# The shifted normalised input: chunks 2 to 7 of each layer copied by SBUF transfers instead of computed by VectorE and GpSimd

**Profiler page.** How to read it: one execution, slowest core, us unless ns; L and a number is a source line. 1 busy time by engine, 2 the same in 40 slices (tenths; PEclk the granted TensorE clock), 3 DMA queues, 4 the chain that set the end, 5 groups by cost and what they waited for, 6 DMA issues and landing times.

```text
span 333.6 us, 8486 instructions; the slowest of 8 cores (332.0 to 333.6 us)
## 1 busy us (share of the span) xinstructions
PE 311.4 (93%) x3638; PEld 199.9 (60%) x3638; DVE 204.1 (61%) x400; ACT 158.1 (47%) x279; POOL 97.4 (29%) x133
## 2 busy tenths in 40 slices
PE   8399999988989999879997999999999999999996
PEld 3299998976878997366675343334533335434443
DVE  2740626057988937878510952995899699840355
ACT  1156169789666877636626003500386500485100
POOL 1250155125411414866300005000450185540000
PEclk9879999999999999989999999999999999999999
DMA  7999000004100000600342000550006400034233
GB/s 171 294 288 247 22 2 2 2 2 179 75 1 4 2 4 2 164 2 3 90 103 48 2 0 2 126 136 0 2 17 147 100 0 2 3 84 113 67 126 128
DMA packets 8391, 23.02 MB, mean 69 GB/s; under 512 B 1406, under 2 KB 2942, under 8 KB 7710
## 3 DMA queue, kind: packets, MB, share of 16 engines
q1 hardware_dynamic: 8306, 22.35, 25.1%
q0 software_dynamic: 48, 0.13, 0.1%
HBM read 11.94 MB, written 2.10 MB: 42 GB/s over the span
## 4 chain that ended last, share of the span: by engine, by line
PE 73%; DVE 9%; ACT 7%; DMA 4%; issue 2%; POOL 2%; SPq 1%; POOLq 0%
PE ps L630 38%; PE ps L509 9%; PE ps L645 6%; PE ps L550 5%; ACT arena L864 4%; DMA arena<-q_toeplitz 3%; DVE arena L1136 2%; PE ps L768 2%; PE ps L517 2%; PE ps L486 2%; PE ps L472 2%; ACT arena L869 1%; PE ps L568 1%; PE ps L619 1%; DVE small L1121 1%
## 5 line engine op out<-in xcount | busy, mean ns | idle before, releaser
L630 PE MATMUL ps<-arena,late 128*32 128x512 f32 (+3 forms) x840 | 84.2, 556 | 0.2
L630 PEld LDWEIGHTS ps<-arena,late 128*32 128x32 f32 x840 | 33.3, 108 | 49.3 <-issue 46.8
L1111 DVE TENSOR_TENSOR arena<-ps,arena 64x256 f32<-64x256 f32 x64 | 27.1, 423 | 28.2 <-ACT arena L864 27.7
L630 PE MATMUL ps<-arena,l3w 128*32 128x512 f32 (+3 forms) x432 | 41.7, 546 | 0.2 <-DVE arena L1089 0.2
L851 ACT ACTIVATE arena<-ps 112x512 f32<-112x512 f32 (+2 forms) x56 | 31.9, 594 | 18.9 <-PE ps L509 9.5
L846 ACT ACTIVATE arena<-xs,small 128x512 f32<-128x512 f32 (+2 forms) x27 | 18.1, 755 | 45.2 <-DVE small L1079 45.2
L509 PE MATMUL ps<-data,arena 128*112 128x128 f32 (+1 forms) x320 | 36.3, 274 | 0.2 <-DVE arena L1174 0.2
L509 PEld LDWEIGHTS ps<-data,arena 128*112 128x112 f32 (+1 forms) x320 | 35.2, 172 | 1.7 <-issue 1.6
L550 PE MATMUL ps<-arena,tk 112*64 112x128 f32 (+3 forms) x320 | 31.6, 253 | 2.0 <-ACT arena L869 1.9
L630 PEld LDWEIGHTS ps<-arena,l3w 128*32 128x32 f32 x432 | 19.4, 108 | 22.9 <-issue 22.3
L864 ACT ACTIVATE arena<-ps 32x512 f32<-32x512 f32 (+1 forms) x48 | 28.2, 587 | 8.3 <-PE ps L550 7.3
(11 more groups left out here) (136 smaller groups left out, 450.5 us busy)
## 6 DMA issues: line engine op xcount, KB each, us to landing
arena<-arena SPq DMA_DIRECT2D x48, 132.0 KB, 2.4
xs<-x_rows SPq DMA_DIRECT2D x1, 2048.0 KB, 8.6
arena<-arena SPq DMA_DIRECT2D x16, 119.0 KB, 2.3
arena<-k_toeplitz SPq DMA_DIRECT2D x1, 1568.0 KB, 17.2
xs<-x_bands SPq DMA_DIRECT2D x3, 512.0 KB, 7.2
out<-xs SPq DMA_DIRECT2D x3, 512.0 KB, 2.7
late<-late_weights SPq DMA_DIRECT2D x1, 1376.0 KB, 26.7
tv<-v_table SPq DMA_DIRECT2D x1, 896.0 KB
```

Source lines behind the costliest of these rows:

```text
L630: last = nc.tensor.matmul(ps[C * r:C * (r + 1), n if bank is None else bank, W * q.start:W * q.stop], w[:, r, dx, :], buf[:, q0 + q.start: ...
L1111: last = nc.vector.tensor_tensor(part, bank[NF * s:NF * (s + 1)], part, ALU.mult)
```

**Starting point.**

- median of 3 executions: 335.46 us (335.16 to 335.96)
- profiled execution: its time, its span: 335.39 us, 333.6 us
- granted TensorE clock, mean over the span, all cores: 0.985
- TensorE matmul busy: 311.4 us, 93% of the span
- VectorE busy: 204.1 us, 61%
- ScalarE busy: 158.1 us, 47%
- GpSimd busy: 97.4 us, 29%
- chain that ended last, by engine: PE 73%, DVE 9%, ACT 7%, DMA 4%, issue 2%, POOL 2%
- steps of normalising, L846 ACT / L1089 DVE / L1417 POOL, 27 each: 18.1 / 21.4 / 22.8 us busy
- shift copies of 132 KB (48), issue to landing: 2.4 us

**Computes.**

```python
x = x + L0(_gn(x))   # 1x1 and depthwise convs, 8x8 FFT product, layer norm
x = x + L1(_gn(x))   # conv3x3 -> gelu -> conv3x3 -> dct, times a gate: relu(conv3x3) -> 1x1 -> sigmoid; conv3x3
x = x + L2(_gn(x))   # conv3x3 -> bn -> prelu -> conv3x3 -> bn, plus x and a Haar edge term
x = x + L3(_gn(x))   # conv3x3 -> bn -> relu -> conv3x3 -> bn, plus x, relu
```

**Change tried.** From chunk 2 (`HYB = 2`) on, `nin[1]` is written by transfers from `nin[0]`, two for each chunk (one for each half of the partitions), issued by SyncE as ScalarE finishes the chunk. VectorE and GpSimd do their first three steps only (chunks 0 and 1). TensorE waits, for chunk n from 2 on, for the copies of chunks n and n + 1. The Haar term of layer 2 on VectorE waits for the copy of its chunk.

```diff
@@ -307,6 +310,15 @@
         def shifted_copy(stage, n):
 
             return hid_land[n % HID_SEMS], 32 * (CH // HID_SEMS * stage + n // HID_SEMS + 1)
+
+        def nin_copy(l, n):
+
+            m = (CH - HYB) * (l - 1) + n - HYB
+            return nin_land[m % HID_SEMS], 32 * (m // HID_SEMS + 1)
+
+        def by_engines(l, n):
+
+            return (HYB + 1) * (l - 1) + min(n, HYB - 1) + 2
 
         def inner(ap, n, shift=0, p0=0, p1=P):
 
@@ -415,6 +427,18 @@
             sp.dma_start(region(LATE, N_LATE_CONST), late_const_in).then_inc(late_land, 16)
             sp.dma_start(raw.rearrange("p e n -> p (e n)"), experts_in).then_inc(exp_land, 16)
 
+            def shift_inputs(l):
+
+                for n in range(HYB, CH):
+                    land, done = nin_copy(l, n)
+                    if done > 32:
+                        sp.wait_ge(land, done - 32)
+                    sp.wait_ge(nin_a, normalized(l, n))
+                    q0, q1 = QC * n, QC * (n + 1)
+                    low = q0 + (n == HYB)
+                    sp.dma_start(nin[1][0:64, low:q1], nin[0][0:64, low:q1]).then_inc(land, 16)
+                    sp.dma_start(nin[1][64:P, q0 + 1:q1 + 1], nin[0][64:P, q0:q1]).then_inc(land, 16)
+
             def shift_rows(stage, bufs, ready):
 
 
@@ -429,10 +453,13 @@
                     sp.dma_start(shifted[64:P, q0 + 1:q1 + 1], aligned[64:P, q0:q1]).then_inc(land, 16)
 
             sp.wait_ge(pads, 1)
+            shift_inputs(1)
             shift_rows(0, feat, gelu_a)
             sp.wait_ge(hid_pads, 1)
             shift_rows(1, hid, gated_a)
+            shift_inputs(2)
             shift_rows(2, hid, prelu_a)
+            shift_inputs(3)
             shift_rows(3, hid, l3_a)
 
             for n0, n1 in STORES:
@@ -649,8 +676,10 @@
 
             def wait_nin(l, n):
                 pe.wait_ge(nin_a, normalized(l, n))
-                pe.wait_ge(nin_l, normalized(l, n))
-                pe.wait_ge(nin_u, normalized(l, n))
+                pe.wait_ge(nin_l, by_engines(l, n))
+                pe.wait_ge(nin_u, by_engines(l, n))
+                for m in range(n, min(n + 2, CH)) if n >= HYB else ():
+                    pe.wait_ge(*nin_copy(l, m))
 
             def in_parts(l):
 
@@ -998,8 +1027,8 @@
                                      scale=bn_s[:, 0:1]).then_inc(l2_h, 1)
                 if n == 0:
                     act.wait_ge(x_scale, 1)
-                act.wait_ge(nin_l, normalized(2, n))
-                act.wait_ge(nin_u, normalized(2, n))
+                act.wait_ge(nin_l, by_engines(2, n))
+                act.wait_ge(nin_u, by_engines(2, n))
                 nc.scalar.activation(chunk(xq, n), chunk(xq, n), ACT.Identity, bias=x_bias, scale=x_gain).then_inc(x_nin, 1)
             for e in range(4):
                 act.wait_ge(edge_full, e + 1)
@@ -1084,7 +1113,7 @@
                 if l == 1:
 
                     dve.wait_ge(x0_add, 2 * LB)
-                for step in range(CH + 1):
+                for step in range(HYB + 1):
                     q0, q1 = rows_of(step)
                     nc.vector.tensor_scalar(nin[1][64:P, q0 + 1:q1 + 1, LEFT:LEFT + W], xq[64:P, q0:q1, :], rstd[64:P, :],
                                             nmr[64:P, :], ALU.mult, ALU.add).then_inc(nin_u, 1)
@@ -1323,8 +1352,10 @@
             for n in range(CH):
 
                 dve.wait_ge(nin_a, normalized(2, n))
-                dve.wait_ge(nin_l, normalized(2, n))
-                dve.wait_ge(nin_u, normalized(2, n))
+                dve.wait_ge(nin_l, by_engines(2, n))
+                dve.wait_ge(nin_u, by_engines(2, n))
+                if n >= HYB:
+                    dve.wait_ge(*nin_copy(2, n))
                 for to, src in zip(haar, nin):
                     q0, q1 = QC * n, QC * (n + 1) if n < CH - 1 else to.shape[1]
                     last = nc.vector.scalar_tensor_tensor(to[:, q0:q1, :], src[:, q0:q1, LEFT:LEFT + W:2], k("haar"),
@@ -1411,9 +1442,9 @@
                 if l == 1:
 
                     pool.wait_ge(x0_add, 2 * LB)
-                for step in range(CH + 1):
+                for step in range(HYB + 1):
                     q0, q1 = rows_of(step)
-                    q0, q1 = q0 + (step > 0), min(q1 + 1, NQ)
+                    q0, q1 = q0 + (step > 0), q1 + 1
                     nc.gpsimd.tensor_scalar(nin[1][0:64, q0:q1, LEFT:LEFT + W], xq[0:64, q0:q1, :], rstd[0:64, :],
                                             nmr[0:64, :], ALU.mult, ALU.add).then_inc(nin_l, 1)
```

More of the change, by code:

```diff
@@ L115 @@
 HID_SEMS = 4
+HYB = 2
 RAW_PARTS = (0, CH // 4), (CH // 4, CH // 2), (CH // 2, 3 * CH // 4), (3 * CH // 4, CH - 1), (CH - 1, CH)
@@ L285, in build @@
         hid_land = [sem("hid_land%d" % n) for n in range(HID_SEMS)]
+        nin_land = [sem("nin_land%d" % n) for n in range(HID_SEMS)]
         l2a_full, haar_ready, l2_h, l2_neg, prelu_a, edge_full, etmp_ev, etmp_pad, x_scale, x_nin, edge_near, x_pre, l2b_full = (
```

**Predicted.** The prediction took TensorE to bound the kernel where the change acts; hidden steps gave nothing, and three entry stalls of about 0.6 us made 335.46 + 1.8 = 337.3 us, range 336.2 to 339.0.

**Effect.** Slower: a run takes 1.0% more time than it did.

The changed kernel took 339.12 us (median of 4, 338.53 to 339.30) where the kernel before, in the same runs, took 335.65 us (335.16 to 335.96). The ratio is 1.0104, with a 95% interval of 1.0089 to 1.0119: slower by 3.5 us. The forecast was 337.3 us, range 336.2 to 339.0: the right direction, and a loss half the size of the real one. All of these executions ran at the chip's faster pace; of those in the experiments, two of the kernel before and two of the kernel with four more issues fell into its slower state, and the ratios leave them out.

The account below looks back on a forecast made before the run.

Parts of the forecast that it names:

- The removed steps were hidden, their removal gives nothing.: Layers 1 to 3: six of nine VectorE and GpSimd steps go; layer 2's nine took 7.60 us beside TensorE's 20.92, no gain.
- Chunk 2 needs a chain of ScalarE, four issues and a landing, because it reads the first row of chunk 3.: Layer 2 entry: copies land at 245.3 or 245.8 us, TensorE asks at 244.8, so it stalls 0.5 to 1.0 us.
- Later chunks never stall.: First convolution, chunks after chunk 2: copies come every 1.1 us against 2.6 us of TensorE work, so no stall.
- Three stalls of about 0.6 us make 1.8 us.: Entries of layers 1 to 3, same order in each: one TensorE stall of about 0.6 us per layer, 1.8 us added.

**Why the forecast had the right cause and too small a loss.**

The change makes VectorE and GpSimd normalise two chunks of the shifted input instead of eight in each of three layers, and copies the rest by transfers. It cost 3.5 us (335.65 to 339.12 us). The main cause is shown: at the entry of each layer TensorE finishes the two computed chunks and waits for a transfer, 0.70 us in layer 2 of the slowest core (the "0.70 <-DMA arena<-arena" of its row). With the same transfers added to the kernel before and no computing engine waiting for them the kernel was as fast as before (ratio 0.9999, interval 0.9989 to 1.0010); with the changed kernel's transfers kept and only the half of a copy waited for that the chunk reads, so that the wait ends one issue earlier, 2.6 of the 3.5 us came back.

**"The removed steps were hidden, their removal gives nothing."** Right. VectorE and GpSimd worked 16 us less each. With the copies only from chunk 3 on, where five ninths of the steps are still gone, layers 2 and 3 took 49.11 and 44.44 us against 49.09 and 44.41 before, neither gain nor harm.

**"Chunk 2 needs a chain of ScalarE, four issues and a landing, because it reads the first row of chunk 3."** Right as a chain; these are layer 2's times on the slowest core. Relative to ScalarE's start I had chunk 2 done at 2.54 us; it was 2.52. I had the fourth issue at 4.24; it began at 4.37. I had the landing 2.31 us later, or 2.8 under load; it took 2.39. TensorE started 0.14 after it, which I had left out.

The Trainium skill, "DMA: Bandwidth & Descriptors", section "Anatomy of one DMA — SWDGE (gpsimd) path", puts a transfer at about 2.0 us fixed, mostly the confirmation that the last byte has landed, plus bytes over 436 GB/s. It states this fit for transfers issued by GpSimd; my estimate from it for 132 KB is 2.3 us, and the traces agree for most of SyncE's, with 2.3 to 2.4 us; single ones took up to 4.5 us.

The Trainium skill, "Perfetto Trace Analysis", section "DMA Instruction — HWDGE (DVE, Sync)", says that the profiled window of such an issue ends when the sequencer is free, not when the data has moved. The trace agrees: issues of about 0.6 us, landings about 2.4 us after their start. A queue row that looks idle can still have the transfer that everyone waits for.

**"Later chunks never stall."** Right in all three layers: each has one hole on a copied chunk, at the first one. The margin is thin all the same. With the copies only from chunk 3 on, the first copied chunk is asked for 2.6 us later, and TensorE still waited for it in layer 1 on six of eight cores, 0.77 us on the slowest, where the copy took 4.35 us to land.

**"Three stalls of about 0.6 us make 1.8 us."** This is the step that failed: the term was mis-sized. The layers lost 1.15, 0.92 and 1.19 us, 3.26 us as means of the cores. The cores that lost least lost 0.8 us in each layer, 2.4 us together, so about 0.6 us of the error is the plain wait and about 1 us is what came on top on some of the cores, the slowest above all (estimates from the layer times). Three things are in the difference:

- The idle time was 0.70 us, near the middle of the 0.5 to 1.0 that I had worked out; I had summed with 0.6, near its lower end, and without the 0.14 us between landing and first matmul.
- A wait costs more than its idle time. The two chunks before it take 5.39 us and not 5.2, probably as the last matmuls run out with none behind them. Layer 2's first convolution, from its first matmul to the next convolution, took 21.81 us against 20.92: 0.9 us for a hole of 0.70. Where only the needed half was waited for, the hole was 0.02 us on one core and layer 2 still took 0.2 us longer than before.
- Issues of this queue are not all 0.6 us long. Some take 1 to 2.2 us, before the change as well (the kernel before has two to four of 1 us or more in each core from layer 1 on), but then they cost nothing that the layer times show. The change put three issues in a row on the path at each entry. Layer 3's second one took 1.63 us on one core, which lost 1.7 us there. One core had a 2.13 us issue ahead of the last hidden copies of layer 1; TensorE's wait there was 2.31 us instead of 1.9, its clock fell to a mean of 0.79 over 8 us, and this core lost 2.9 us in layer 1. The metric takes the slowest core, so such events enter it nearly undiluted.

That long issues are part of the loss is read from the traces; no run removed them alone. Adding four issues ahead to shift them did not move them (ratio 1.0106 against 1.0104), so a count of issues is not their cause. In the traces each of the 259 issues of 1 us or more, over seven kernels, overlaps a 16 KB transfer of kind `instruction` on queue q8, the loading of the engines' programs by its name, and 330 of 4862 short ones do. That makes these loads the likely cause, but it stays open, as no run changed them. It was not tried whether another queue has long issues.

**What to carry to other kernels.**

Replacing hidden work of an engine by a transfer trades throughput that was free for latency that may not be: normalise, issue, issue, issue and landing took 6.8 us here, so work out when the consumer asks for the first copied piece and leave it a margin of about two microseconds: most copies landed in 2.4 us, but a slow one in 4.35, and a margin of about 1.2 us (my estimate: 4.35 less 2.4 and the 0.77 us still waited) was too thin for it. This kernel also moved 0.48 MB of kind `instruction` while it ran, and the long issues and slow copies stand beside these transfers, so an awaited chain of issues can meet one. Count each issue that stands in a row ahead of the awaited one, and let the consumer wait only for the half that it reads; this one change of a wait was worth 2.6 us here. Where the consumer is TensorE, treat a stall of 2 to 3 us as dearer than itself, as its clock may fall behind it.

**What the runs showed of the hardware.**

- 36 more transfers of 132 KB, 4.9 MB in stretches that ran at up to 150 to 200 GB/s, beside TensorE, ScalarE and VectorE at work, cost nothing measurable (ratio 0.9999). ScalarE's nine steps took 6.04 us in the kernel before and in the changed one.
- An issue on SyncE's queue takes 0.46 to 0.49 us when the queue has been quiet and 0.54 to 0.60 us in a row of them; single ones take 1 to 2.3 us. Some stand at nearly the same place in the sequence on all cores (the 90th or 91st from layer 1 on, in the changed kernel and again with four more issues ahead of layer 1); others, as the second or third of layer 3, on some cores only.
- Each of the 259 issues of 1 us or more, in the traces of seven kernels, overlaps a 16 KB transfer of kind `instruction` on queue q8; 330 of the 4862 under 0.7 us do. Of 689 copies that took 2.8 us or more to land, 672 overlap one.
- Holes of 0.7 us left TensorE at its full clock (1.00 in the windows around them), and after holes of 1.9 us 72 matmuls took 2.2 us as ever; after one of 2.31 us they took 3.83 us, at a granted clock of 0.79 over 8 us. With a hole of 3.34 us the granted clock was 0.70 over the 8 us with the hole and 0.87 over the next 8 us; one of 3.10 us on the same core left it at 1.00. Three holes of 9.1 us together made 14.0 us of loss on that core.
